# The same steps of a macaron layer in another order on four engines, and seven blank products more in the head

## The edit

The order strings of TensorE, ScalarE, VectorE and GpSimd are replaced. Every step stays, with its instructions and waits as they were; `warm:7` is added in TensorE's list between `ffn_k:0b` and `turn:1`. Some steps move between VectorE and GpSimd: to VectorE go among others `w_low:fv`, `x_low:1`, `x_low:3`, `residual:1`, `residual:2`, `mix_r_low:2`, `square_low:2`, `k_decay:0`; to GpSimd `w_low:fk`, `w_low:v`, `mix_k_low:2`, `mix_k_low:3`, `q_decay:0`, `q_decay:1`, `k_decay:1`, `k_decay:4`, `x_low:2`, `square_low:4`. In TensorE's list the products of the attention of the first chunks move too: `g:0` and `g:1` stand before `k:0`. In the diff TensorE's and GpSimd's lists are whole, those of ScalarE and VectorE are cut.

```diff
 
 PE_ORDER = """
-warm:12 turn:0 warm:8 ffn_k:0a ffn_k:0b turn:1 ffn_v:0a ffn_r:0 ffn_v:0b turn:2 ffn_k:1 ffn_r:1 ffn_v:1 b_turn:0
-turn:3 ffn_k:2 q:0 ffn_r:2 q:1 k:0 ffn_v:2 v:0 k:1 ffn_k:3 g:0 g:1 k:2 q:2 k:3 g:2 ffn_r:3 g:3 scores:0 state:0 q:3
-ffn_v:3 within:0 scores:1 across:0 v:1 v:2 v:3 state:1 within:1 scores:2 across:1 k:4 q:4 k:5 v:4 q:5 project:0
-state:2 within:2 scores:3 across:2 g:4 k:6 q:6 state:3 scores:4 within:3 project:1 across:3 state:4 k:7 v:5 v:6
-state:5 within:4 scores:5 across:4 q:7 project:2 project:3 turn:4 within:5 scores:6 across:5 g:5 g:6 state:6 scores:7
-within:6 turn:5 across:6 v:7 g:7 project:4 within:7 state:7 y_turn:6 project:5 across:7 ffn_r:4 y_turn:7 ffn_k:4
-project:6 turn:6 project:7 ffn_k:5 ffn_r:5 ffn_v:4 turn:7 ffn_k:6 ffn_v:5 ffn_r:6 ffn_k:7a ffn_k:7b ffn_v:6 ffn_r:7
+warm:12 turn:0 warm:8 ffn_k:0a ffn_k:0b warm:7 turn:1 ffn_r:0 ffn_v:0a ffn_v:0b turn:2 ffn_k:1 ffn_r:1 ffn_v:1
+b_turn:0 turn:3 ffn_k:2 q:0 q:1 g:0 g:1 k:0 k:1 ffn_r:2 ffn_k:3 ffn_v:2 scores:0 v:0 ffn_r:3 k:2 g:2 q:2 k:3 state:0
+within:0 scores:1 across:0 g:3 ffn_v:3 q:3 v:1 v:2 v:3 state:1 within:1 scores:2 across:1 q:4 k:4 k:5 state:2 within:2
+scores:3 across:2 v:4 q:5 project:0 q:6 state:3 within:3 scores:4 across:3 k:6 project:1 g:4 state:4 within:4 k:7 v:5
+v:6 across:4 state:5 scores:5 q:7 project:2 turn:4 project:3 within:5 g:5 across:5 scores:6 state:6 v:7 within:6
+scores:7 across:6 turn:5 g:6 g:7 project:4 state:7 within:7 y_turn:6 across:7 project:5 ffn_r:4 y_turn:7 ffn_k:4
+project:6 turn:6 project:7 ffn_k:5 ffn_r:5 ffn_v:4 turn:7 ffn_v:5 ffn_k:6 ffn_r:6 ffn_k:7a ffn_k:7b ffn_v:6 ffn_r:7
 ffn_v:7a ffn_v:7b
 """
 ACT_ORDER = """
-w_high:fk decays:0 rests:0 prev_k:0 w_high:fr turned:0 w_high:fv prev_r:0 relu:0a relu:0b norm:1 square:0b
-mix_r_high:0 turned:1 prev_k:1 prev_r:1 ffn_gate:0 w_high:k mix_r_high:1 turned:2 w_high:q relu:1 prev_k:2 square:1
...
+rests:0 w_high:fk decays:0 prev_k:0 w_high:fr turned:0 w_high:fv relu:0a prev_r:0 relu:0b norm:1 square:0b
+mix_r_high:0 turned:1 prev_k:1 prev_r:1 ffn_gate:0 w_high:q w_high:k mix_r_high:1 turned:2 relu:1 prev_k:2 square:1
...
 DVE_ORDER = """
-stats:0a stats:0b moments:0 norm:0a norm:0b gammas:0 mask:0 mix_k:0a mix_k:0b stats:1 moments:1 w_low:fk stats:2
-mix_r:0a square:0a moments:2 mix_r:0b mix_r_low:0 norm:2 mix_k:1 mix_r:1 ffn_out:0a ffn_out:0b residual:0a stats:3
...
-square_low:6 mix_r_low:7a square:7a square:7b ffn_out:6 square_low:7a square_low:7b ffn_out:7a residual:7a ffn_out:7b
-residual:7b
+stats:0a stats:0b moments:0 norm:0a norm:0b mix_k:0a mix_k:0b stats:1 moments:1 square:0a stats:2 moments:2 mix_r:0a
+mix_r:0b gammas:0 w_low:fv mix_r_low:0 norm:2 mix_k:1 mix_r:1 ffn_out:0a ffn_out:0b stats:3 residual:0b moments:3
...
+ffn_out:5 mix_k_low:7b residual:5 square_low:6 square:7a mix_r_low:7b square:7b ffn_out:6 square_low:7b residual:6
+ffn_out:7a residual:7a ffn_out:7b residual:7b
...
 POOL_ORDER = """
-rstd:0 rstd:1 rstd:2 w_low:fr residual:0b rstd:3 b_rstd:0 w_low:q residual:1 mix_r_low:2 w_low:fv b_rstd:1
-square_low:2 w_low:g x_low:1 residual:2 b_rstd:2 mix_r_low:3 k_decay:0 square_low:3 s_decay:1 residual:3 s_decay:2
-s_decay:3 b_rstd:3 q_decay:3 y_low:0 k_decay:2 s_decay:4 x_low:3 s_decay:5 k_decay:3 q_decay:4 s_decay:6 q_decay:5
-y_low:1 s_decay:7 s_decay:8 q_decay:6 s_decay:9 k_decay:5 s_decay:10 y_low:2 s_decay:11 rstd:4 y_low:3 q_decay:7
-k_decay:6 rstd:5 s_decay:12 s_decay:13 mix_k_low:4 s_decay:14 y_low:4 k_decay:7 mix_r_low:4 y_low:6 rstd:6 y_low:7b
-rstd:7 mix_k_low:6 mix_k_low:7a residual:4 residual:5 mix_r_low:7b residual:6
+rstd:0 w_low:fr rstd:1 w_low:fk rstd:2 residual:0a rstd:3 b_rstd:0 w_low:q mix_k_low:2 w_low:g b_rstd:1 mix_k_low:3
+w_low:v mix_r_low:3 b_rstd:2 q_decay:0 q_decay:1 s_decay:1 square_low:3 s_decay:2 residual:3 k_decay:1 b_rstd:3
+x_low:2 s_decay:3 k_decay:2 s_decay:4 q_decay:3 s_decay:5 k_decay:3 q_decay:4 y_low:0 s_decay:6 s_decay:7 y_low:1
+k_decay:4 q_decay:6 s_decay:8 s_decay:9 rstd:4 s_decay:10 y_low:2 s_decay:11 y_low:3 q_decay:7 k_decay:6 s_decay:12
+rstd:5 s_decay:13 s_decay:14 mix_r_low:4 y_low:4 k_decay:7 mix_k_low:4 y_low:6 rstd:6 square_low:4 rstd:7 residual:4
+mix_k_low:7a mix_r_low:7a square_low:7a
 """
```

More of the change, by code:

```diff
@@ L43 @@
 ACT_ORDER = """
-w_high:fk decays:0 rests:0 prev_k:0 w_high:fr turned:0 w_high:fv prev_r:0 relu:0a relu:0b norm:1 square:0b
-mix_r_high:0 turned:1 prev_k:1 prev_r:1 ffn_gate:0 w_high:k mix_r_high:1 turned:2 w_high:q relu:1 prev_k:2 square:1
-prev_r:2 b_norm:0 ffn_gate:1 mix_k_high:2 x_high:0 turned:3 mix_r_high:2 prev_k:3 prev_r:3 relu:2 q_neg:0 square:2
-q_exp:0 square_high:2 ffn_gate:2 w_high:v q_neg:1 k_neg:0 q_exp:1 w_high:g k_exp:0 mix_k_high:3 values:0 k_neg:1
-x_high:1 relu:3 k_exp:1 w_high:o gates:0 square:3 square_high:3 mix_r_high:3 gates:1 k_neg:2 k_exp:2 q_neg:2 q_exp:2
@@ L49 @@
[L49 to L53, removed]
@@ L54 @@
-square_high:4 relu:5 square:5 mix_k_high:6 ffn_gate:5 mix_r_high:6 square_high:5 turned:7 prev_k:7 prev_r:7
-mix_k_high:7a relu:6 mix_k_high:7b square:6 mix_r_high:7a square_high:6 relu:7a ffn_gate:6 mix_r_high:7b relu:7b
-square_high:7a square_high:7b ffn_gate:7
+rests:0 w_high:fk decays:0 prev_k:0 w_high:fr turned:0 w_high:fv relu:0a prev_r:0 relu:0b norm:1 square:0b
+mix_r_high:0 turned:1 prev_k:1 prev_r:1 ffn_gate:0 w_high:q w_high:k mix_r_high:1 turned:2 relu:1 prev_k:2 square:1
+prev_r:2 b_norm:0 mix_k_high:2 ffn_gate:1 x_high:0 turned:3 w_high:g prev_k:3 prev_r:3 q_neg:0 relu:2 q_exp:0 square:2
@@ new lines @@
+mix_r_high:2 q_neg:1 square_high:2 q_exp:1 gates:0 gates:1 k_neg:0 mix_k_high:3 k_exp:0 w_high:v k_neg:1 k_exp:1
+relu:3 mix_r_high:3 square:3 ffn_gate:2 x_high:1 w_high:o values:0 ffn_gate:3 k_neg:2 k_exp:2 gates:2 square_high:3
+q_neg:2 q_exp:2 k_neg:3 k_exp:3 b_norm:2 gates:3 q_neg:3 q_exp:3 values:1 x_high:2 values:2 b_norm:3 values:3 y_high:0
+q_neg:4 q_exp:4 k_neg:4 k_exp:4 x_high:3 k_neg:5 k_exp:5 q_neg:5 q_exp:5 values:4 y_high:1 q_neg:6 q_exp:6 k_neg:6
+k_exp:6 gates:4 y_high:2 k_neg:7 k_exp:7 values:5 values:6 norm:4 y_high:3 q_neg:7 q_exp:7 turned:4 prev_k:4 prev_r:4
@@ L57 @@
+gates:5 norm:5 values:7 mix_r_high:4 y_high:4 turned:5 prev_k:5 prev_r:5 gates:6 gates:7 y_high:5 mix_r_high:5
+mix_k_high:4 mix_k_high:5 y_high:6 y_high:7a ffn_gate:4 y_high:7b relu:4 square:4 turned:6 square_high:4 prev_k:6
+prev_r:6 relu:5 mix_k_high:6 square:5 square_high:5 mix_r_high:6 ffn_gate:5 turned:7 prev_k:7 prev_r:7 mix_k_high:7a
+relu:6 mix_k_high:7b square:6 square_high:6 relu:7a mix_r_high:7a mix_r_high:7b ffn_gate:6 relu:7b square_high:7a
+square_high:7b ffn_gate:7
 """
 DVE_ORDER = """
-stats:0a stats:0b moments:0 norm:0a norm:0b gammas:0 mask:0 mix_k:0a mix_k:0b stats:1 moments:1 w_low:fk stats:2
@@ L70 @@
-mix_r:5 gated:5 b_residual:4 y_low:5 s_add:14 mix_k_low:5 gated:6 b_residual:5 outputs:7 stats:6 moments:6 mix_r_low:5
-gated:7a gated:7b norm:6 y_low:7a b_residual:6 stats:7a b_residual:7 stats:7b mix_k:6 moments:7 mix_r:6 square_low:4
-norm:7a norm:7b mix_r_low:6 square_low:5 ffn_out:4 mix_k:7a mix_k:7b mix_r:7a mix_r:7b mix_k_low:7b ffn_out:5
-square_low:6 mix_r_low:7a square:7a square:7b ffn_out:6 square_low:7a square_low:7b ffn_out:7a residual:7a ffn_out:7b
-residual:7b
+stats:0a stats:0b moments:0 norm:0a norm:0b mix_k:0a mix_k:0b stats:1 moments:1 square:0a stats:2 moments:2 mix_r:0a
@@ new lines @@
+mix_r:0b gammas:0 w_low:fv mix_r_low:0 norm:2 mix_k:1 mix_r:1 ffn_out:0a ffn_out:0b stats:3 residual:0b moments:3
+b_stats:0a b_stats:0b b_moments:0 mix_r_low:1 norm:3 mix_k:2 mix_r:2 ffn_out:1 residual:1 first_low:0 b_stats:1
+mix_k:3 mix_r:3 mask:0 b_moments:1 q_phi:0 w_low:k b_norm:1 q_phi:1 b_flip:1 mask:1 mix_r_low:2 k_phi:0 square_low:2
+k_flip:0 k_phi:1 k_flip:1 ffn_out:2 x_low:1 residual:2 b_stats:2 b_moments:2 w_low:o powers:0 k_phi:2 masked:0
+k_decay:0 q_phi:2 s_add:0 k_phi:3 s_add:1 b_flip:2 outputs:0 k_flip:2 ffn_out:3 y_flip:0 k_flip:3 b_stats:3
@@ new lines @@
+b_moments:3 q_phi:3 q_decay:2 masked:1 s_add:2 b_flip:3 s_add:3 gated:0 outputs:1 y_flip:1 masked:2 q_phi:4 k_phi:4
+s_add:4 k_flip:4 s_add:5 k_phi:5 outputs:2 k_flip:5 masked:3 x_low:3 q_phi:5 gated:1 y_flip:2 s_add:6 b_residual:0
+q_decay:5 q_phi:6 s_add:7 outputs:3 masked:4 k_phi:6 b_residual:1 y_flip:3 gated:2 s_add:8 stats:4 s_add:9 k_decay:5
+moments:4 k_phi:7 k_flip:6 k_flip:7 gated:3 s_add:10 outputs:4 s_add:11 y_flip:4 q_phi:7 masked:5 b_residual:2
+b_residual:3 mix_k:4 stats:5 mix_r:4 moments:5 outputs:5 s_add:12 masked:6 y_flip:5 gated:4 s_add:13 outputs:6
@@ new lines @@
+masked:7 mix_k:5 mix_r:5 gated:5 s_add:14 b_residual:4 y_low:5 gated:6 outputs:7 b_residual:5 stats:6 moments:6
+gated:7a gated:7b mix_r_low:5 norm:6 y_low:7a y_low:7b b_residual:6 mix_k_low:5 stats:7a b_residual:7 stats:7b mix_k:6
+moments:7 mix_r:6 norm:7a norm:7b square_low:5 mix_k_low:6 ffn_out:4 mix_r_low:6 mix_k:7a mix_k:7b mix_r:7a mix_r:7b
+ffn_out:5 mix_k_low:7b residual:5 square_low:6 square:7a mix_r_low:7b square:7b ffn_out:6 square_low:7b residual:6
```

(1 more changed line is left out.)

## The program it belongs to

```python
x = x + 0.5 * ffn(layernorm(x))
x = x + attn(layernorm(x))
x = x + 0.5 * ffn(layernorm(x))

def ffn(x):                       # 256 x 256 weights
    xr = mu_r * x + (1 - mu_r) * x_prev
    xk = mu_k * x + (1 - mu_k) * x_prev
    return sigmoid(xr @ W_r.T) * (square(relu(xk @ W_k.T)) @ W_v.T)

def attn(x):                      # 8 heads of 64
    q, k = elu(x @ W_Q.T) + 1, elu(x @ W_K.T) + 1
    v = x @ W_V.T
    # over the tokens, for each head:
    #   S = gamma * S + outer(k_t, v_t); z = gamma * z + k_t
    #   out_t = (q_t @ S) / (q_t . z + 1e-6)
    return (out * sigmoid(x @ W_g_w.T + b)) @ W_O.T
```

## Where the time went without the edit

| | before |
|---|---|
| time, median of 3 runs | 148.02 us (147.99 to 148.72) |
| the profiled execution's own time | 148.61 us |
| its span on the slowest core | 146.8 us (all cores 143.5 to 146.8) |
| TensorE busy | 131.5 us, 90% |
| VectorE busy | 116.2 us, 79% |
| ScalarE busy | 96.0 us, 65% |
| GpSimd busy | 78.9 us, 54% |
| mean granted TensorE clock, that core | 0.975 |

### Profiler output for the unedited kernel

How to read it: one execution, slowest core, us unless ns; L and a number is a source line. 1 busy time by engine, 2 the same in 40 slices (tenths; PEclk the granted TensorE clock), 3 DMA queues, 4 the chain that set the end, 5 groups by cost and what they waited for, 6 DMA issues and landing times. The chain is left out here.

```text
span 146.8 us, 4710 instructions; the slowest of 8 cores (143.5 to 146.8 us)
## 1 busy us (share of the span) xinstructions
PE 131.5 (90%) x1780; PEld 120.6 (82%) x1780; DVE 116.2 (79%) x249; ACT 96.0 (65%) x197; POOL 78.9 (54%) x108
## 2 busy tenths in 40 slices
PE   7993997999999899999995999999899799999971
PEld 7883995897899889889984998899778689999860
DVE  0696798898949929969876699999687878789973
ACT  3287699999769874375950624677668415999530
POOL 5127049694643961626469568674756333264650
PEclk9998799999999999999999999999999779999999
DMA  4699800000300400223631520224202000000223
GB/s 124 174 341 288 284 9 7 0 0 0 75 3 20 123 4 0 54 51 73 170 96 29 139 60 11 65 56 103 65 4 74 2 4 0 0 4 2 71 87 127
DMA packets 10678, 10.27 MB, mean 70 GB/s; under 512 B 1312, under 2 KB 9248, under 8 KB 10656
## 3 DMA queue, kind: packets, MB, share of 16 engines
q1 hardware_dynamic: 10368, 9.84, 24.1%
q10 hardware_dynamic: 288, 0.14, 0.3%
HBM read 4.47 MB, written 1.05 MB: 38 GB/s over the span
## 5 line engine op out<-in xcount | busy, mean ns | idle before, releaser
L542 POOL TENSOR_TENSOR Sd<-S,power 128x260 f32<-128x260 f32 x14 | 10.0, 717 | 10.4 <-DVE S L917 10.4
L467 POOL TENSOR_TENSOR X<-X,fout 128x512 f32<-128x512 f32 (+1 forms) x7 | 9.2, 1311 | 10.0 <-DVE X L467 5.2
L489 POOL TENSOR_TENSOR yl<-yg,yh 128x512 fp32r<-128x512 f32 (+1 forms) x7 | 8.5, 1214 | 9.3 <-ACT yh L725 4.9
L784 DVE BATCH_NORM_STATS2 bn<-X 128x6 f32<-128x256 f32 x24 | 9.0, 417 | 3.6 <-DMA X<-x 3.0
L529 POOL TENSOR_TENSOR ve<-mv,ln_eps 128x2 f32<-128x2 f32 x10 | 4.7, 472 | 11.8 <-DVE mv L790 11.7
L531 POOL TENSOR_TENSOR rs<-ve,m_half 128x2 f32<-128x2 f32 x12 | 9.2, 769 | 3.4 <-DVE ve L794 2.6
L892 DVE STREAM_TRANSPOSE raw_<-phi_k 128x512 f32<-128x512 f32 x8 | 8.8, 1113 | 0.5 <-DMA kt<-raw_ 0.5
L704 ACT ACTIVATE gate<-ring,half_b 128x256 f32<-128x256 f32 x16 | 6.6, 466 | 3.6 <-DVE yg L963 3.5
L725 ACT ACTIVATE yh<-yg 128x512 fp32r<-128x512 f32 (+1 forms) x9 | 5.1, 580 | 5.9 <-issue 4.8
L687 ACT ACTIVATE ex_k<-ring 128x512 f32<-128x512 f32 x8 | 4.7, 590 | 6.3 <-PE ring L996 6.3
L963 DVE SCALAR_TENSOR_TENSOR yg<-gate,yt 128x512 f32<-128x512 f32 x6 | 6.1, 1025 | 2.9 <-issue 0.9
(11 more groups left out here) (154 smaller groups left out, 466.2 us busy)
## 6 DMA issues: line engine op xcount, KB each, us to landing
kt<-raw_ SPq DMA_DIRECT2D x16, 128.0 KB, 2.6
yt<-raw_ SPq DMA_DIRECT2D x24, 64.0 KB, 2.1
out<-X SPq DMA_DIRECT2D x8, 128.0 KB, 1.8
X<-x SPq DMA_DIRECT2D x3, 256.0 KB, 6.7
xn_f<-xn_f SPq DMA_DIRECT2D x12, 64.0 KB, 2.2
phi_k<-w_k SPq DMA_DIRECT2D x1, 512.0 KB, 8.0
phi_q<-w_q SPq DMA_DIRECT2D x1, 512.0 KB, 9.1
qd<-w_v SPq DMA_DIRECT2D x1, 512.0 KB, 10.1
```

Of the source, the lines that this page charges most:

```text
L467: eng.tensor_tensor(X[:, chunks, :], X[:, chunks, :], fout[j % 2][:, z, :], ALU.add).then_inc(s_res, worth(half))
L489: eng.tensor_tensor(in_blocks(yl[c % 2], half), yg[:, :, cols_of(half)].rearrange("p n (d t) -> p n d t", t=ROWS), in_blocks(yh[c % 2], ha ...
L542: pool.tensor_tensor(Sd[:, :, :], S[n % STATES][:, :, :], power[:, :, HALF:HALF + 1].to_broadcast((P, PT, V1)), ALU.mult).then_inc(s_Sd, 1)
L784: last = dve.bn_stats(bn[:, at_, z, :], X[:, Z * g + z, :])
```

## Measured

The edit saved 6.3% of the run time.

The changed kernel took 138.62 us (median of 4 runs, 138.40 to 139.32), the kernel before 148.00 us (4 runs, 147.77 to 148.72). The ratio is 0.9365 with a 95% interval of 0.9321 to 0.9408: 9.4 us less. The predicted 146.7 us and its range, 143.9 to 149.2 us, missed it. Some executions of any of these kernels run one die at a granted clock of 0.82 to 0.92 and take longer; ratios and intervals leave these out, medians do not.

What follows compares the result with a forecast made beforehand. TensorE, busy 90% of the span, was taken as the bound; 148.0 us less 0.6 (clock, by the blank products) less 0.7 (waits on VectorE, or on ScalarE fed by it) gave 146.7 us, range 143.9 to 149.2 us.

Steps and rivals of the forecast that it cites:

- I give back a sixth: Where TensorE waits for VectorE or VectorE-fed ScalarE: of about 4 us less VectorE busy time, a sixth, 0.7 us, is saved.
- The blanks: In the head, seven more blank products cost 0.85 us inside TensorE's 2.37 us wait and save 0.6 of 1.3 us clock loss.
- The second clock drop: Around 114 to 122 us, clock 0.71 and 0.87 costs 1.4 us; orders there change only a little, so nothing was counted.
- the direction: Whole kernel: faster, 148.0 to 146.7 us; chance of faster by over 0.5% was 0.58.
- TensorE as the bound: Whole kernel: TensorE is busy 90% of the span, so time can only come from its clock and its waits.
- the mark of the collisions: VectorE's subtractions into mixl_k took 1273 ns, same shape into ksl 680 ns, which looked like GpSimd working on SBUF simultaneously.
- The way to the other side: In the middle, strict orders make two new 1 us TensorE stops, each with a clock dip: about 149.5 us; slower chance 0.24.

## Looking back

### Why the prediction was wrong

**Main cause.** The kernel became 9.4 us faster (148.0 to 138.6 us) mainly because VectorE and GpSimd no longer held each other up on SBUF. With the old orders and GpSimd's full-size operations turned into fills that read nothing, the kernel took 142.3 instead of 148.1 us; on another chip, with VectorE's two-input operations turned into fills and one-input transposes instead and GpSimd untouched, the ratio was 0.963 (0.9535 to 0.9725). In the new orders the same fills on GpSimd changed nothing (139.0 against 138.6 us). So roughly 6 us of the 9.4 are contention, seen from both sides; the size is rough, as the four runs of the first lay between 139.8 and 143.4 us and the stand-ins on VectorE were shorter than what they stood for (485 against 680 ns). With either stand-in TensorE's waits for low parts, 3.0 us on the slowest core before, were gone on all eight cores. The Trainium skill ("SBUF — State Buffer", "Who interferes with whom") says that a VectorE instruction with two SBUF inputs contends with a GpSimd instruction that reads SBUF and not with one that only writes it; the fills agree: a 128x512 subtraction of VectorE went from 1273 to 682 ns.

**The step that failed: "I give back a sixth".** The prediction said that VectorE would be busy about 4 us less, that most of its work has slack behind TensorE, and that only a sixth of it, 0.7 us, would reach the end. Two sizes were off. First the relief: with the old orders kept, VectorE was busy 8.5 us less once GpSimd's full-size operations did not read, and GpSimd, which the sum left out, was busy 6.8 us less once VectorE took at most one input from SBUF (6.4 and 6.6 us less in the changed kernel itself, where steps have moved as well). Both lose by a collision: GpSimd's subtraction into `mixl_r` took 2.27 us beside a VectorE operation, 1.28 us alone, and TensorE waited 0.61 us for it. Second the share that counts: no row stood behind the sixth, and taking the collisions away was worth 5.8 us, over a third of those 15 us and eight times the 0.7. The waits of TensorE on low parts looked small one by one, 0.3 to 1.0 us each, but there were several, one behind the other, since every engine keeps a strict order. That makes 3.0 us; how the rest of the 5.8 reached the end was not followed. TensorE's idle time fell from 16.6 to 7.9 us between two cores whose clock dropped only at the very end (1.7 us of that is filled by the blank products).

**The blanks: mis-sized.** The prediction priced seven blank products at 7/16 of 1.95 us, 0.85 us, and thought that 1.5 us of idle time would remain. But a blank product is two rows of the trace: "x16" was the eight products of `warm:8`, and the seven took 1.72 us, with 0.46 us of idle time behind them. It counted half of the clock loss as saved, 0.6 us. The half clock in the head went away wholly, from four of eight cores to none. Without the blanks the changed kernel took 139.7 us, which makes them worth about 1.0 us, not resolved from the noise. Added alone to the kernel before they brought nothing (ratio 1.000, 0.9958 to 1.0042), though the clock stayed up in the head there too; a new stop of 0.9 to 1.9 us came at about 75 us on six cores, with the clock halved behind it on three.

**The second clock drop: counted as nothing.** The prediction held that the orders there change only a little. Before, the clock fell on two cores at 113 to 118 us, behind TensorE's stop for `yh`, which all eight cores had (1.1 to 1.8 us). In the changed kernel the stop is gone, and the drop with it. That is the new order and not the contention: with the old orders and GpSimd's full-size operations reading nothing, the stop stayed on seven cores (0.9 to 1.5 us), and with the stand-ins on VectorE on all eight (0.8 to 2.5 us), with the clock dropping behind it on two. A new drop came on two cores at 79 us. By busy time times the missing clock, all drops cost the slowest core about 2.7 us before and 1.5 us after.

**What was right:** the direction, TensorE as the bound, and the mark of the collisions (1273 against 680 ns for the same shape). **The way to the other side**, that one engine waits for the other in the new orders and TensorE gets new stops of 1 us, did not come: the one new stop, 1.65 us before 78 us with a clock drop behind it on two cores, has no releaser at all.

**What stays open.** Without reads on GpSimd the two orders still stand 3.4 us apart (142.3 and 139.0 us). In it are the half clock in the head (six of eight cores in the profile of the first) and stops that belong to the old order: 2.4 to 3.8 us before `turn:1`, 0.9 to 1.5 us for `yh` on seven cores, and on four 0.8 to 1.2 us before a product of v that waited for its bank. With the blanks added to the old orders without reads the ratio was 0.951 against 0.961, inside the interval. How the 3.4 us divide is not settled.

### What to carry to other kernels

Compare the mean duration of one operation and shape with the same shape elsewhere in the trace: if it is 1.3 to 2 times as long and the other of VectorE and GpSimd is busy, both engines pay, so add up both excesses. In a kernel of strict lists where TensorE is busy 90% of the span, do not price such an excess by a guessed share: add up all waits of TensorE for what the slowed operations write, short ones too, on several cores (here 3.0 us, where 5.8 was measured). And follow a stop by the operation that waits, not by a fixed stretch of time, as it moves when what stands before it gets shorter. Whether contention is the cause can be tried without touching the order: let one side do work of the same length that reads nothing from SBUF.

### What the runs showed of the hardware

- A float32 normalisation on VectorE (`xn_b`, 128x256, one SBUF tensor and two scalars per partition) is slowed as well: 837 ns before, 409 ns after. Operations with one input from PSUM and block transposes are not: 0.67 to 0.68 us for `at` and 0.70 to 0.71 us for `raw_<-y` at 128x512 on every core of both kernels.
- Small operations of GpSimd lose as well: ten `ve` of 128x2 elements took 470 ns each in the kernel before and 199 ns once VectorE took at most one input from SBUF.
- A stop of TensorE of 1.65 us that nothing releases came just before 78 us on all eight cores of the changed kernel (1.5 to 1.8 us at 78 to 80 us without the blanks), and at about 75 us on six cores of the kernel before once seven products had been added. The kernel before itself has none there. Its cause is open: whether it is the supply of instructions was not tried.
